# Unread products in the prologue, rows loaded on all partitions, three sets of statistics, a new order: an attention pair on one core

### What does this kernel compute?

```python
# block 0: group norm (32 groups of 4 channels), full attention over the 256 positions of an image
h = group_norm(x, gn_scale, gn_bias)
q, k, v = h @ wq + bq, h @ wk + bk, h @ wv + bv
attn = softmax((q @ k.T) * c ** -0.5)
x = (attn @ v) @ wo + bo + x
# block 1: linear attention with 8 heads of 16 channels
q, k, v = split(x @ w_qkv + b_qkv)
q, k = softmax(q, over=channels_of_a_head), softmax(k, over=positions)
out = (k.T @ v applied to q, head by head) @ w_out + b_out
y = x + out * sigmoid(gamma) + beta
```

### What does the change do?

- `turn_over` takes a width; the list begins with four products of 128 columns and nine of 256, and 15 more of 256 columns stand at nine later places of TensorE's prologue, up to `u_product(1)`.
- Four vectors (the scale and bias of the norm, bq, bv) and the value part of b_qkv are loaded as columns, one element on each of 128 partitions; bo, the query part of b_qkv, b_out, gamma and beta are loaded as rows on all partitions. The transposes of vectors, the diagonals and the products with ones are gone. The sigmoid is made on 128 x 128 values (exponential on ACT, sum on POOL, reciprocal on VectorE); y's bias is added on VectorE, with parts from POOL; `wout_rows` moves from VectorE to POOL, the copy of val_bias from ACT to VectorE, which adds bo.
- `STAT_SETS` has three sets, the last with four images. The second product of `means` is gone; the negated mean is made from the deviation and the channel's mean.
- The lists of all four engines are put in a new order.

```diff
-    STAT_SETS = [(0, 2), (2, 4), (4, 6), (6, 8)]
+    STAT_SETS = [(0, 2), (2, 4), (4, 8)]
...
-            for r, v in EARLY_VECTORS:
-                load_vec(r, v, early_in)
+            for n, v in ((GNS, gn_scale), (GNB, gn_bias), (BQ, bq), (BV, bv)):
+                sp.dma_start(vec[:, n:n + 1], column(v)).then_inc(columns_in, 16)
             load_x(3)
             load_x(4)
-            for r, v in LATE_VECTORS:
-                load_vec(r, v, late_in)
+            sp.dma_start(bo_b[:, :], every_row(bo)).then_inc(bo_in, 16)
             sp.dma_start(w1[:, :, :], w_qkv.rearrange("k (a c) -> k a c", a=3)).then_inc(w1_in, 16)
+            sp.dma_start(gamma_b[:, :], every_row(flat(gamma))).then_inc(gamma_in, 16)
             sp.dma_start(wout_s[:, :], w_out).then_inc(wout_in, 16)
+            sp.dma_start(bq1_b[:, :], every_row(b_qkv[0:C])).then_inc(rows_in, 16)
+            sp.dma_start(bout_b[:, :], every_row(b_out)).then_inc(rows_in, 16)
+            sp.dma_start(beta_b[:, :], every_row(flat(beta))).then_inc(rows_in, 16)
+            sp.dma_start(vec[:, BV1:BV1 + 1], column(b_qkv[2 * C:3 * C])).then_inc(bv1_in, 16)
...
+            def sigmoid_plus():
+                pool.wait_ge(sig_exp, 1)
+                pool.tensor_tensor(sig_d[:, :], sig_e[:, :], ones[:, :], ALU.add).then_inc(sig_plus, 1)
+
+            def wout_rows():
+                pool.wait_ge(sig_ready, 1)
+                pool.wait_ge(wout_in, 16)
+                pool.tensor_tensor(wout_sig[:, :], wout_s[:, :], sig[:, :], ALU.mult).then_inc(wout_ready, 1)
...
-                dve.tensor_copy(neg_mean[:, a:z], mean_ps[:, a:z]).then_inc(neg_mean_ready, 1)
+                dve.tensor_tensor(neg_mean[:, a:z], dev_ps[:, a:z], mv[:, a:z, 0], ALU.subtract).then_inc(neg_mean_ready, 1)
...
             def bias_products():
-                pe.wait_ge(early_ready, 1)
+                pe.wait_ge(columns_in, 16 * 4)
...
-                pe.matmul(dev_ps[:, a:z], own_less_group[:, :], mv[:, a:z, 0], start=True, stop=True)
-                pe.matmul(mean_ps[:, a:z], group_neg[:, :], mv[:, a:z, 0], start=True, stop=True).then_inc(mean_done, 1)
+                pe.matmul(dev_ps[:, a:z], own_less_group[:, :], mv[:, a:z, 0], start=True, stop=True).then_inc(mean_done, 1)
```

More of the change, by code:

```diff
@@ L57, in build @@
         w1_lo = sb("w1_lo", [P, 3, C], F32R)
[L59 to L63, removed]
+        COLUMNS = 5
+        GNS, GNB, BQ, BV, BV1 = range(COLUMNS)
+        vec = sb("vec", [P, COLUMNS])
+        bo_b, bq1_b, bout_b, gamma_b, beta_b = (sb(n, [P, C]) for n in ("bo_b", "bq1_b", "bout_b", "gamma_b", "beta_b"))
         turned = sb("turned", [P, 3 * C])
@@ L134, in build @@
         wvT_ps, wvo_ps = banks[4][:, 0:C], banks[4][:, C:2 * C]
-        dev_ps, mean_ps, var_ps = (banks[6][:, n * B:(n + 1) * B] for n in range(3))
-        rows_ps = banks[6][:, 0:3 * C]
+        dev_ps, var_ps = (banks[6][:, n * B:(n + 1) * B] for n in range(2))
+        y_bias_ps = banks[6][:, 0:C]
         val_bias_ps = banks[7][:, 0:C]
@@ L543, in _ @@
-            pT_copy(3)
-            u_high(6)
-            k_copy(0)
-            k_exp_t(1)
-            x1T_high(2)
+            s_exp(3)
+            x1T_high(0)
+            u_high(5)
+            pT_copy(2)
+            h_high(6)
+            pT_copy(3)
+            s_exp(4)
+            k_exp_t(0)
+            v_copy(0)
+            x1T_high(1)
+            val_copy(5)
+            u_high(6)
+            h_high(7)
+            pT_copy(4)
+            k_copy(0)
+            x1T_high(2)
+            k_exp_t(1)
@@ L767, in _ @@
             first_mean_a()
-            fold_copy()
             h_norm(0)
-            set_means(2)
+            channel_stats(4)
             set_variances(1)
@@ L773, in _ @@
             h_norm(1)
-            late_copy()
-            set_neg_means(2)
+            channel_stats(5)
             set_scales(1)
-            set_variances_own(2)
             h_norm(2)
             u_low(0)
-            set_variances(2)
-            h_norm(3)
             channel_stats(6)
             channel_stats(7)
+            set_means(2)
+            u_low(1)
+            h_norm(3)
+            s_max(0)
+            set_variances_own(2)
+            set_neg_means(2)
+            u_low(2)
+            val_bias_rows()
+            set_variances(2)
+            s_max(1)
+            sigmoid()
             set_scales(2)
-            set_means(3)
-            u_low(1)
-            s_max(0)
             h_norm(4)
-            set_neg_means(3)
-            set_variances_own(3)
-            u_low(2)
-            s_max(1)
+            u_low(3)
+            s_max(2)
             h_norm(5)
-            s_max(2)
-            set_variances(3)
-            set_scales(3)
-            wout_rows()
-            u_low(3)
+            h_norm(6)
             x1_rows(0)
+            s_max(3)
             u_low(4)
-            h_norm(6)
-            y_bias_copy()
-            s_max(3)
             x1_rows(1)
@@ L843, in _ @@
+            ctx_mask(2)
+            q_sums(3)
+            q_recip(2)
             k_max(4)
             q_bias(4)
+            q_recip(3)
+            y_rows(1)
             x1T_low(5)
-            q_recip(2)
             q_maxima(4)
-            x1_rows(6)
-            k_recip(2)
+            k_recip(3)
+            s_max(7)
             k_max(5)
-            q_sums(3)
+            y_rows(2)
+            x1T_low(6)
             q_bias(5)
-            ctx_mask(1)
-            x1T_low(6)
-            x1_rows(7)
@@ L1160, in _ @@
             u_product(6)
-            pe.wait_ge(val_ready, 8)
+            pe.wait_ge(x1_ready, 3)
+            att_product(3)
+            kT_product(1)
+            x1_transposes(2)
+            pe.wait_ge(val_ready, 6)
             k_transposes(0)
-            x1_transposes(2)
-            att_product(3)
-            ctx_product(0)
             pe.wait_ge(u_lo_ready, 7)
             qv_product(1)
+            pe.wait_ge(k_ready, 1)
+            val_product(6)
+            ctx_product(0)
+            pe.wait_ge(kexp_ready, 2)
+            kT_product(2)
+            att_product(4)
+            pe.wait_ge(v_ready, 2)
+            u_product(7)
+            x1_transposes(3)
+            pe.wait_ge(val_ready, 7)
             k_transposes(1)
```

579 lines of the change are left out of this document (250 added, 329 removed).

### What does the profiler show before the change?

One profiled execution on the slowest core, in us unless ns is written; L12 is line 12 of the kernel. 1 busy time (PEld: TensorE's weight loads), 2 busy tenths in 40 slices (PEclk: granted clock), 3 DMA queues, 4 the chain that ended last, 5 costly groups with the idle time before them and its releaser, 6 DMA issues.

```text
span 68.6 us, 1525 instructions
## 1 busy us (share of the span) xinstructions
PE 62.8 (91%) x478; PEld 60.7 (88%) x478; DVE 47.6 (69%) x166; ACT 44.1 (64%) x130; POOL 36.5 (53%) x71
## 2 busy tenths in 40 slices
PE   2999499999999999999999999999999999999530
PEld 2987499899999998999999999999999999998430
DVE  1048554548958857959894999989968999873520
ACT  0457232536198994588979958894955897985400
POOL 5860040571818999902989255560999393843000
PEclk9999955555599999999999999999999999999999
DMA  0997600000000000000000000002000010114222
GB/s 0 239 248 258 174 1 0 0 0 0 0 0 10 5 5 0 0 0 0 10 5 0 0 0 0 0 0 76 0 10 0 0 66 10 55 35 143 79 84 76
DMA packets 3151, 2.73 MB, mean 40 GB/s; under 512 B 316, under 2 KB 3143, under 8 KB 3143
## 3 DMA queue, kind: packets, MB, share of 16 engines
q1 hardware_dynamic: 2566, 2.37, 11.5%
q10 hardware_dynamic: 576, 0.26, 1.4%
HBM read 1.58 MB, written 1.05 MB: 38 GB/s over the span
## 4 chain that ended last, share of the span: by engine, by line
PE 71%; DMA 6%; POOL 6%; DVE 4%; issue 4%; SPq 3%; ACT 2%; DVEq 0%; POOLq 0%
PE bank L1015 9%; PE bank L974 8%; PE bank L975 7%; PE bank L976 7%; PE bank L1069 6%; DMA x_all<-in_x 6%; PE bank L991 5%; PE bank L1051 5%; PE bank L1006 4%; PE bank L1022 3%; PE bank L1044 3%; PE bank L1057 2%; PE bank L1062 2%; PE bank L904 2%; DVE y_all L748 2%
## 5 line engine op out<-in xcount | busy, mean ns | idle before, releaser
L328 POOL TENSOR_TENSOR q<-q,q_inv 128x256 f32<-128x256 f32 x8 | 5.0, 623 | 7.4 <-DVE q_inv L737 7.4
L1015 PE MATMUL bank<-vals,probsT 128*128 128x129 f32 x64 | 8.5, 274 | 0.0
L276 POOL TENSOR_TENSOR rstd<-var_g,neg_half 128x2 f32<-128x2 f32 x4 | 3.2, 800 | 8.8 <-DVE var_g L632 8.8
L1015 PEld LDWEIGHTS bank<-vals,probsT 128*128 128x128 f32 x64 | 7.8, 191 | 0.0
L451 ACT ACTIVATE probs<-bank,neg_smax 128x256 f32<-128x256 f32 x16 | 6.8, 483 | 0.0
L323 POOL TENSOR_TENSOR q<-q,q_max 128x256 f32<-128x256 f32 x8 | 5.0, 625 | 3.3 <-DVE q_max L729 3.2
L312 POOL TENSOR_TENSOR hT_lo<-hT,hT_hi 128x256 fp32r<-128x256 f32 x7 | 5.1, 729 | 3.0 <-ACT hT_hi L440 3.0
L991 PE MATMUL bank<-wvo,hT 128*128 128x128 f32 x32 | 6.4, 334 | 0.0
L610 DVE BATCH_NORM_STATS2 stats<-bank 128x6 f32<-128x256 f32 x8 | 3.2, 425 | 4.4 <-PE bank L904 4.4
L446 ACT ACTIVATE uT_hi<-bank,a_bias 128x256 fp32r<-128x256 f32 x8 | 3.9, 481 | 3.5 <-PE bank L976 3.5
L689 DVE SCALAR_TENSOR_TENSOR uT_lo<-bank,a_bias,uT_hi 128x256 fp32r<-128x256 f32 x8 | 3.9, 482 | 3.0 <-ACT uT_hi L446 2.7
(11 more groups left out here) (151 smaller groups left out, 216.7 us busy)
## 6 DMA issues: line engine op xcount, KB each, us to landing
out_y<-y_all SPq DMA_DIRECT2D x8, 128.0 KB, 1.7
x_all<-in_x SPq DMA_DIRECT2D x3, 256.0 KB, 4.1
x_all<-in_x SPq DMA_DIRECT2D x2, 128.0 KB, 2.5
w<-in_L_conv_w_qkv SPq DMA_DIRECT2D x1, 192.0 KB, 2.9
wq_s<-in_L_conv_wq ACTq DMA_DIRECT2D x1, 64.0 KB, 2.5
wk_s<-in_L_conv_wk ACTq DMA_DIRECT2D x1, 64.0 KB, 2.9
wv_s<-in_L_conv_wv ACTq DMA_DIRECT2D x1, 64.0 KB, 3.3
wo_s<-in_L_conv_wo ACTq DMA_DIRECT2D x1, 64.0 KB, 3.4
```

The source lines that it names most:

```text
L328: pool.tensor_tensor(grouped(q[:, b, :]), grouped(q[:, b, :]), over_heads(q_inv[:, b, :]), ALU.mult).then_inc(q_ready, 1)
L1015: m = pe.matmul(att_ps[:, j, :], probsT[:, b % RING, k, j * P:(j + 1) * P], vals[:, b, k, :], start=(k == 0), stop=(k == J - 1))
```

### How long did it take before?

| | us |
|---|---|
| median of 3 runs | 69.97 |
| lowest, highest | 69.88, 71.7 |
| profiled execution, its whole time | 70.45 |
| profiled execution, span from first to last instruction | 68.6 |

### What was expected?

TensorE was taken as the bound, 91% busy but at 1.2 GHz for much of the first 18.7 us. 24.0 + 32.8 + 6.4 = 63.2 us of span, plus 1.85 outside it, gave 65.0 us, range 63.2 to 69.0.

### What happened to the run time?

Change in run time: -6.5%.

The changed kernel takes **65.48 us** (median of four executions, 65.26 to 66.64) against 70.84 for the kernel before beside it. The ratio is 0.935, with an interval of 0.931 to 0.940. The forecast was 65.0, in a range of 63.2 to 69.0. In two later comparisons the same kernel had medians of 65.45 and 65.76; one of the six executions behind the last figure took 146.1 us, and without it the median is 65.05. The medians of before there were 70.23 and 70.04.

The account below looks back on a forecast made before the run.

Parts of the forecast that it names:

- The start: TensorE's opening unread products: 11 become 4 narrow and 9 wide, 2.35 us as before, taken as no change.
- the bound of 1.3: Upper case for the start: narrow products costing two fp32 passes each, 4 x 0.43, so 1.3 us later.
- The statistics' chain: Prologue with clock held: variances(0) at about 7.0, u_product(0) at 10.75 instead of 14.70, u_product(1) at 12.6 instead of 18.32.
- The fillers hide under the chain: TensorE's 22 passes, fillers included, from 7.85 up to u_product(0) take 2.5 us, hidden under the statistics' chain.
- From u_product(1) to x1_transposes(0): TensorE 9.9 us, VectorE 10.7 us, so VectorE binds as much; x1_transposes(0) ends at 24.0, against 29.17.
- The 23.0 "without waits": Forecast end of x1_transposes(0) without waits; 1.0 us for waits was added to reach 24.0.
- The four POOL operations for the sigmoid: Four 128x128 operations of 0.4 us each, hidden behind u and s products; first x1 rows up to 1 us later.
- The loads: Four single-element columns on SP's queue: issue 0.6 us later, engines 0.4 (at most 0.83), landed by about 6.3.
- this rival: Columns come late: each us past 6.3 delays variances(0) and all behind until u_product(1); 66.7 us; chance 0.05.
- The rest: After x1_transposes(0): 32.8 us if TensorE stays as full as before, then the 6.4 us tail.
- The rival that the new order starves TensorE: In-order waits turn VectorE's spare 4.7 us into TensorE gaps: half gives 67.4 us, all 69.7; chance 0.20.
- The rival on the clock: Fillers do not hold the clock from 8.5 us; u_product(1) at 16.2, time 67.1 (65.5 to 68.4); chance 0.24.

Follow-up runs that it names:

- the second POOL order: Changed kernel with POOL's w1_low moved behind h_low(3), and x_plus_bias(0) and y_bias_parts behind h_low(4); 65.53 us, against 65.45 for the changed kernel.
- the shorter start: Changed kernel with both POOL moves, without the four narrow start products, five instead of three products behind the weights' transposes; 64.75 and 65.23 us.
- Without the gap products: Changed kernel without the 15 later unread products at nine places, the 13 at the start kept; medians of 66.77 and 66.53 us.

### Why was the prediction right, step by step?

The number was right within 0.5 us, and for the reason given: the first 18.7 us at 1.2 GHz were the reserve, and the clock is up through most of them now, from 4.85 to 6.7 us on. Its steps, in the three profiles of the changed kernel. The end of x1_transposes(0) is read from the chain of waits (the row below is the first profile's), as the 29.17 of before was the earlier trace rows:

| step (us) | forecast | first | second | third |
|---|---|---|---|---|
| variances(0) start | 7.0 | 7.83 | 7.55 | 7.65 |
| u_product(0) starts | 10.75 | 11.19 | 10.83 | 11.00 |
| u_product(1) starts | 12.6 | 13.09 | 12.73 | 12.91 |
| x1_transposes(0) end | 24.0 | 24.70 | 24.12 | 23.95 |
| from there to the end | 39.2 | 39.0 | 39.0 | 39.0 |
| span | 63.2 | 63.7 | 63.1 | 63.0 |

```profile
24.48 0.22 PE bank L983 x2
```

- *The start* was taken as no change and cost 0.4 us. The chain of waits of the changed kernel begins as below, where the earlier trace rows has 2.72 us for eleven products. Narrow products do not cost half; the bound of 1.3 was too wide, the value taken too low. The 0.4 us did not reach the end: without the four narrow products `u_product(0)` came no sooner.

```profile
1.25 3.14 PE bank L874 x13
4.39 0.85 PE bank L881 x4
```

- *The statistics' chain* has two errors of opposite sign. Up to variances(0) it was 0.55 to 0.83 too short: the narrow products, and the passes up to 4.8 to 6.7 us at the lower level. From there to `u_product(0)` it was 0.4 too long: 3.3 to 3.4 us against 3.75. Rstd began 0.64 behind the variances, not 0.78, and from the end of rstd to the end of `h_norm(0)` it took 0.93, not 1.2, since only one of the two parts of set 1 fell in between.
- *The fillers hide under the chain*: right behind `variances(0)`, not ahead of it. Without them, in the run of 65.03 whose clock came up at 7.3, it is 3.23 us from there to `u_product(0)`, with them 3.3 to 3.4. Ahead of it they stand on the path while the clock is low: that run has `variances(0)` at 7.53, no later than the changed kernel, and a version with the products whose clock came up at 7.9 has it at 8.38. That a low clock makes them dear there is what the forecast called a small loss.
- *From u_product(1) to x1_transposes(0)*: forecast 11.4 us, measured 11.6, 11.4 and 11.0. The parts are less right than the sum, so some of this is luck. The 23.0 "without waits" does not follow from its own terms: 12.6 and VectorE's 10.7 make 23.3, with TensorE's 9.9 it is 22.5. VectorE's busy time of 10.96 in the first profile looks like the 10.7, but added up as the forecast did, operation by operation, it is about 13: in the rows an operation begins before the one ahead of it has ended. The four normalisations took 2.9 instead of 1.7, the "small things, estimated 3.0 together" 4.3; the latter hid a reciprocal of 128x128 that took 0.94 us, and the former took up to three times their row of 0.415 beside POOL. The 1.0 of waits was put to handoffs; TensorE has 1.10 of gaps from 12.6 to 24.0 in the first profile (0.8 and 0.3 in the others), and two waits, 1.0 us together, came from POOL. The four POOL operations for the sigmoid were called hidden behind products, and that step failed: they, and `w1_low`, cost VectorE time by running at the same moment. The kernel before showed a sign of it that I passed over: by its groups of instructions (columns as in the earlier trace rows) the scales take 536 ns on average, where the row of the first of them has 0.22 us.

```profile
L639 DVE TENSOR_SCALAR gn_a<-rstd,vec 128x2 f32<-128x2 f32 x4 | 2.1, 536 | 0.8 <-POOL rstd L276 0.8
```

- *The loads*: forecast to land by 6.3, measured 7.0, so the 0.4 us that the single elements were given was too little, and even the upper bound of 0.83. In the first and third profile of the changed kernel nothing waited for them. The sign that was named for this rival, TensorE idle ahead of `bias_products`, did come in small where the clock was up by about 6 us: TensorE's weight loads stood idle 0.28 us there in the second profile (clock up at 4.85), TensorE 0.46 with the second POOL order (5.1) and 0.37 with the shorter start (6.0). The rival's threshold (each us past 6.3 delays the variances) was about 0.6 us too early, since the variances were late as well.
- *The rest*: 32.8 and 6.4 us, right to 0.2. The rival that the new order starves TensorE did not come true after 24.0 us.
- *The rival on the clock* gave 67.1 us. Without the gap products seven of ten executions took 66.5 to 66.9: right in kind, 0.2 to 0.6 too dear. Its mechanism, a clock that comes up and falls again, is what the mean clocks of five of these seven record, though not where. What the forecast did not see is that the first rise itself can be late, at 14.3 in the one profiled, and that it differs between executions of one kernel.
- *Outside the span* I took 1.85 us. The changed kernel had 1.72 to 2.83 in its executions, the kernel before 1.68 to 1.86 in thirty. So the span shrank by about 5 us and the time by up to 1 us less. No run tells why; that stays open.

### What carries over to other kernels?

Read the rate of the busy engine, not its share: 91% before and 91% after hid 10 us at half the clock, and the time of one pass tells the level even where the printed clock does not. Where the clock comes up at differing moments, a comparison of few executions can credit an order of instructions with what belongs to the clock: put the suspected cause into the old kernel alone, as here, before trusting a sum of two halves, and read the mean clock of the executions that have no profile, since the profiled ones may not be typical. And where VectorE binds, list what POOL runs at the same moment; an operation that is "hidden" on POOL can double or triple the one beside it.

### What did the runs show of the hardware?

- `h_norm` and the scales on VectorE, beside a POOL operation, end with it or just behind it: 0.41 to 1.21 us, 0.22 to 0.69. The other way round it is POOL that takes longer: in the second profile of the changed kernel `h_norm(4)` starts first and keeps its 0.41, and POOL's `yb_t` takes 0.59, where it took 0.48 in the first:

```profile
19.27 0.41 DVE L661 TENSOR_SCALAR hT<-xT_all,neg_mean,gn_a 128x256 f32<-128x256 f32 x1
...
19.41 0.59 POOL L292 TENSOR_TENSOR yb_t<-bout_b,sig 128x128 f32<-128x128 f32 x1
```

- The Trainium skill, "SBUF — State Buffer", "Who interferes with whom", has such a shared port, with the one that issues first served first. The lengths agree. By the recorded starts the order agrees only where VectorE is far enough ahead: 0.13 to 0.14 us ahead it kept its time (four cases), 0.04 to 0.13 ahead it was the one that waited (eight), as `h_norm(3)` in the first profile (14.66 against 14.71).
- Beside POOL's rstd, on 128x2 elements, `h_norm(1)` took its 0.41 us: not every POOL operation does this.
- fp32r products of 128 columns took as long as those of 256 at the lower level, 0.2 us.
- With one list for TensorE the clock came up at 4.85, 5.1, 6.3, 6.7 or 7.9 us in five profiles, and without the gap products at 7.3 or 14.3. What sets the moment was not tried.
